# One-hot tiles of an edge sum on GpSimd and ScalarE, a zeroing in pieces, and a normalisation on ScalarE

## The chip, the cores and the metric

The kernel runs on one core of a Trainium2 chip. A core has five engines that work beside one another: TensorE (matrix products, results in PSUM), VectorE, ScalarE, GpSimd and SyncE (here it issues DMAs). Each has a sequencer that reads its instructions, does register arithmetic, waits on semaphores and hands work to the engine. The metric is the device time of one execution in microseconds.

## The reference, cut to what matters

The layer adds three terms to the node features: an attention layer over 200000 edges, a linear-attention mixer over all 12500 nodes, and then a feed-forward layer of experts on the normalised sum. The change touches the weighted sum of the edges and the normalisation that follows it:

```python
ex = jnp.exp(alpha - amax[dst])
denom = jax.ops.segment_sum(ex, dst, num_segments=n)
attn = ex / jnp.maximum(denom[dst], 1e-10)
out = jax.ops.segment_sum(h_src * attn[..., None], dst, num_segments=n)   # 8 heads of 32
...
x = x + gnn + mix            # then: x + ffn(layernorm(x))
```

`dst` is sorted, and denser at low node numbers.

## The kernel before, in words

Everything is float32 in the stages of interest. The nodes are 98 windows of 128 (`NW`), the edges 392 groups of 512 (`GT` = 4 tiles of 128). By the time of the sums the rows `h[src]` of all edges lie gathered in HBM (`d_g`), and `ex` (a weight per edge and head) and the sums `acc` (98 windows of 256 columns and 8 denominators) lie in SBUF.

**Sums** (`edge_sums`, L1558). A program of 492 steps (`STEPS`), made earlier from `dst`: step s treats edge group `g_int[s]` against node window `w_int[s]`. Since `dst` is sorted, a step goes on either to the next group or to the next window; a group that spans two windows is treated twice. In a step
- VectorE writes four one-hot tiles `mm` of 128 x 128 (L1617): element (edge, j) is 1 where `j + 128 * window == dst[edge]`;
- VectorE writes `x` (L1625): the group's 4 x 256 gathered columns times the edge's weight per head; ScalarE copies the 4 x 8 weights themselves beside them (L1640);
- TensorE adds up four products `mm.T @ x` of 264 columns in a PSUM bank (L1655; each is two records, since a float32 product is two instructions);
- VectorE adds the bank to `acc[window]`, two steps later (L1610).

`mm` and `x` have two buffers, PSUM has four (`UE`). The group and window numbers are data, so each of VectorE's and ScalarE's steps loads them from SBUF into a register (L1614, L1606, L1637). `run` (L62) writes the first 12 steps out and loops over the rest, 12 steps a turn. SyncE fetches the groups, 528 KB each, into four buffers (L1592), in order: before group g it waits until group g-2 has landed (L1583) and until the scaling has read group g-4 (L1591). Before all this VectorE zeroes `acc` with one memset (L1602).

**Update** (`node_update`, L1663). 14 blocks of 7 tiles (`BL`). Per block VectorE divides by the denominators (`divide`, L1722), GpSimd adds the other terms (L1764), VectorE takes the statistics of each row (L386, L402), GpSimd makes `1/sqrt(var + eps)` with a power (`pool_close`, L408 and L409), and one block later VectorE normalises the seven tiles into `xf` (`normal`, L1740). TensorE sums the tile's columns and transposes it (L1794, L1797), ScalarE copies the transpose out of PSUM (L1777), and SyncE stores it (L1691). VectorE's order is: divide of the next block, statistics of this one, normalising of the one before. `Link` (L84) chains instructions of one engine by a semaphore; `sem_inc` on `hold` and `pool_hold` carries a wait on the sequencer.

The order of work on each engine is as written; the engines are joined by semaphores alone.

## Time and profile before

| | us |
|---|---|
| median of 3 runs | 4891.74 (4889.82 to 4892.05) |
| profiled execution, its own time | 4880.73 |
| its span | 4879.3 |
| sums, from the memset to the last addition | 2812.1 to 3978.8 |
| update | 3979.2 to 4154.3 |

The span is the time from the first to the last instruction of one execution. Over it TensorE is busy 80%, VectorE 79%, GpSimd 42%, ScalarE 34%; its mean granted TensorE clock is 0.886. The page cuts the span into 40 slices of 122 us; the sums are slices 24 to 32 or so. "Idle before, <-" in a row names what ended an idle time; "issue" is time in which the engine waited for nothing that the profile shows. An engine name with a q (DVEq) is its sequencer. DVE is VectorE, ACT ScalarE, POOL GpSimd, SPq SyncE's queue, PEld TensorE's weight load.

### The profile page before, as it was taken

Reading aid. Unit: us, or ns where it says so; the run is one execution under the profiler, and the core shown is the slowest. Engines: PE = TensorE matmul, PEld = TensorE weight load, DVE = VectorE, ACT = ScalarE, POOL = GpSimd, SP = SyncE. Lnnn points to the kernel's source line nnn. Section 1 sums busy time; section 2 is a strip of 40 time slices with the busy share of each in tenths; the row PEclk is TensorE's granted clock in tenths of the full one; section 3 lists DMA queues with packets and bytes.
Section 4 is the critical chain, followed back from the end, with each engine's and each line's share of the span. In section 5 each row is a group of like instructions: output and inputs, shape, how many; then the busy total and the mean of one; then the engine's idle time right before and its main releaser. Section 6 shows DMA issues by size and latency. Waiting matters only on the chain. (4 is left out here: it accounts for less than half of the span.)

```text
span 4879.3 us, 91841 instructions
## 1 busy us (share of the span) xinstructions
PE 3895.4 (80%) x19784; PEld 2733.1 (56%) x19784; DVE 3864.5 (79%) x8125; ACT 1638.3 (34%) x4513; POOL 2041.1 (42%) x2276
## 2 busy tenths in 40 slices
PE   5997766657888888888777268888888877799999
PEld 4886655523444443444333145666666657688887
DVE  5664777678988888989897989999999999344444
ACT  2332222245655555656565400000000002222222
POOL 3555677767776767676773000000000026122212
PEclk8998788779988888988897589999999985899999
DMA  4667788879998989899896056766655544111111
GB/s 164 234 205 243 236 302 276 282 253 320 292 316 268 321 275 308 293 299 302 290 316 220 0 175 207 207 198 191 181 174 169 162 133 144 60 39 38 36 39 37
DMA packets 449763, 1000.74 MB, mean 205 GB/s; under 512 B 84834, under 2 KB 294046, under 8 KB 449094
## 3 DMA queue, kind: packets, MB, share of 16 engines
q1 hardware_dynamic: 373602, 785.22, 48.2%
q0 software_dynamic: 75312, 212.14, 14.8%
q8 instruction: 96, 1.57, 0.1%
q14 instruction: 189, 1.55, 0.1%
q10 hardware_dynamic: 564, 0.26, 0.0%
HBM read 670.18 MB, written 327.22 MB: 204 GB/s over the span
## 5 line engine op out<-in xcount | busy, mean ns | idle before, releaser
L1215 POOL DMA_INDIRECT edge_ex<-d_h,score_sring x1225 | 1166.2, 952 | 462.2 <-issue 438.3
L1655 PE MATMUL sum_p_o<-sum_x,sum_mm 128*128 128x264 f32 x3936 | 997.3, 397 | 174.9 <-DVE sum_x L1625 156.2
L1655 PEld LDWEIGHTS sum_p_o<-sum_x,sum_mm 128*128 128x128 f32 x3936 | 708.4, 190 | 463.9 <-issue 367.3
L1381 PE MATMUL score_p_hd<-score_hw,score_mt 128*128 128x264 bf16 x4704 | 766.6, 306 | 209.0 <-ACT score_pr L1314 203.2
L1240 DVE TENSOR_TENSOR score_pr<-score_rel,score_p_hd 128x512 f32<-128x512 f32 x980 | 669.6, 683 | 131.0 <-PE score_p_hd L1381 57.1
L1381 PEld LDWEIGHTS score_p_hd<-score_hw,score_mt 128*128 128x128 bf16 x4704 | 435.5, 105 | 510.2 <-issue 253.4
L1308 ACT ACTIVATE score_rel<-score_p_enc 128x512 f32<-128x512 f32 x980 | 585.2, 598 | 202.6 <-PE score_p_enc L1370 199.0
L1764 POOL TENSOR_TENSOR acc_acc<-acc_acc,edge_ex 128x256 f32 (+1 forms) x98 | 78.8, 836 | 1363.2 <-DVE acc_acc L1722 1363.2
L1625 DVE TENSOR_TENSOR sum_x<-sum_hg,edge_ex 128x1024 f32 x492 | 599.2, 1218 | 5.5 <-SPq L1583 3.2
L1247 DVE TENSOR_REDUCE score_red<-score_pr 128x16 f32<-128x528 f32 x784 | 544.6, 695 | 0.0
L1370 PE MATMUL score_p_enc<-score_ew,score_ea 36*128 36x256 bf16 x1960 | 418.1, 297 | 118.9 <-DVE score_mt L1232 58.2
L1640 ACT COPY sum_x<-edge_ex 128x32 f32 x492 | 107.1, 218 | 1060.6 <-PE sum_p_o L1655 1059.0
L1617 DVE SCALAR_TENSOR_TENSOR sum_mm<-all_jrow,edge_w_node,sum_dst 128x512 f32<-128x512 f32 x492 | 369.5, 751 | 40.9 <-issue 29.4
L1980 PE MATMUL ffn_p_f<-ffn_xT,edge_ex 128*128 128x256 f32 x1568 | 348.6, 381 | 17.4 <-DMA ffn_xT<-d_xfT 17.4
L2017 ACT ACTIVATE edge_ex<-ffn_p_f,acc_b 128x256 f32<-128x256 f32 x392 | 185.4, 473 | 483.2 <-PE ffn_p_f L1980 483.2
L1970 PE MATMUL ffn_p_y<-edge_ex 128*128 128x256 f32 x1568 | 346.3, 379 | 0.0
L972 POOL DMA_INDIRECT edge_ex<-d_h,mix_sring x294 | 294.1, 1000 | 108.1 <-issue 87.0
L1980 PEld LDWEIGHTS ffn_p_f<-ffn_xT,edge_ex 128*128 128x128 f32 x1568 | 299.4, 191 | 58.6 <-DMA ffn_xT<-d_xfT 17.5
L1370 PEld LDWEIGHTS score_p_enc<-score_ew,score_ea 36*128 36x128 bf16 x1960 | 111.6, 97 | 386.1 <-issue 281.3
L1314 ACT COPY score_pr<-score_p_hd 128x16 f32<-128x16 f32 x980 | 182.2, 186 | 420.7 <-DVE score_pr L1240 409.6
L1970 PEld LDWEIGHTS ffn_p_y<-edge_ex 128*128 128x128 f32 x1568 | 297.9, 190 | 40.5
L1333 ACT CAST score_dl<-score_dl 128x512 bf16<-128x512 uint8 x490 | 304.8, 622 | 20.1 <-DMA score_dl<-d_loc 19.9
(262 smaller groups left out, 5205.7 us busy)
## 6 DMA issues: line engine op xcount, KB each, us to landing
sum_hg<-d_g SPq DMA_DIRECT2D x392, 528.0 KB, 3.6
d_g<-edge_ex SPq DMA_DIRECT2D x217, 924.0 KB, 12.4
score_hw<-d_hw SPq DMA_DIRECT2D x392, 198.0 KB
score_dl<-d_loc SPq DMA_DIRECT2D x98, 320.0 KB
edge_ex<-d_h,score_sring POOLq DMA_INDIRECT x1225
d_hw<-node_hsp SPq DMA_DIRECT2D x14, 1386.0 KB, 7.7
score_hwx<-d_hw SPq DMA_DIRECT2D x98, 198.0 KB
node_x<-in_x SPq DMA_DIRECT2D x16, 896.0 KB, 5.9
```

The source lines that it names most:

```text
L1215: nc.gpsimd.indirect_dma_start(hg[:, k, j, :], None, t["d_h"][:, :], bass.IndirectOffsetOnAxis(sring[:, k, j:j + 1], 0)).then_inc(gat[k], 16)
L1240: nc.vector.tensor_tensor(pr[:, v, :, :, 0:D], rel[:, v, :].rearrange("p (k h d) -> p k h d", k=2, d=D), p_hd[:, v, :, H:CX].rearrange("p ...
L1247: nc.vector.tensor_reduce(o[:, u % 2, k * 2 * H:(k + 1) * 2 * H], pr[:, v, :, :, :].rearrange("p k h d -> p (k h) d"), AX.X, ALU.add).then ...
L1308: nc.scalar.activation(rel[:, v, :], p_enc[:, v, :], ACT.Relu).then_inc(rel_s, 1)
L1333: nc.scalar.copy(dl[:, b, o:o + W], dl8[:, b, o:o + W]).then_inc(wide_s, 1)
L1370: last = nc.tensor.matmul(p_enc[:, v, k * C:(k + 1) * C], ea[:, b, o:o + P], ew[:, :], start=True, stop=True)
L1381: last = nc.tensor.matmul(p_hd[:, v, k, 0:CX], mt[:, z, e:e + P], table, start=(part == 0), stop=(part == 2))
L1617: nc.vector.scalar_tensor_tensor(mm[:, v, :, :], r.jrow[:, None, :].broadcast_to([P, GT, P]), ph.w_node[:, bass.ds(s, 1)], dst[:, bass.ds( ...
L1625: nc.vector.tensor_tensor(x[:, v, :, 0:C].rearrange("p k (h d) -> p k h d", h=H), rows_g, eg[:, :, :, None].broadcast_to([P, GT, H, D]), A ...
L1655: last = nc.tensor.matmul(p_o[:, u, 0:CX], mm[:, v, k, :], x[:, v, k, :], start=(k == 0), stop=(k == GT - 1))
L1970: last = nc.tensor.matmul(p_y[:, u, b, :], hT[:, u, j, b * P:(b + 1) * P], q.w2[:, j // FK, j % FK, :], start=(j == 0), stop=(j == J - 1))
L1980: last = nc.tensor.matmul(p_f[:, j % 4, 0:B * P], q.w1[:, j // FK, k, (j % FK) * P:(j % FK + 1) * P], xT[:, u, k, :], start=(k == 0), stop ...
```

## The change

In the sums the one-hot tiles leave VectorE. ScalarE first computes `local = dst - 128 * window` (128 x 4; for this `w_node` changes its sign). GpSimd then compares `jrow` with a column of `local` for tiles 0 and 1. ScalarE makes tiles 2 and 3 as `relu(1 - |local - j|)`, with two Abs of 128 x 128 and one Relu of 128 x 256. `mm` gets four buffers instead of two, and TensorE waits for both makers. `acc` is zeroed in pieces: 14 windows first, and 7 more after the scaling in each of the first 12 steps. In the update ScalarE normalises: VectorE computes `shift = -mean * rstd`, and ScalarE writes `xf = rstd * x2 + shift`, two tiles ahead of its copies. GpSimd waits before closing a block until the block two back has been normalised.

```diff
-            link(V.tensor_scalar(ph.w_node[:, :], st[:, :], float(P), None, ALU.mult))
+            link(V.tensor_scalar(ph.w_node[:, :], st[:, :], float(-P), None, ALU.mult))
...
-        mm = f.sb("mm", [P, 2, GT, P])
+        mm = f.sb("mm", [P, UE, GT, P])
+        local = f.sb("local", [P, UE, GT])
+        away = f.sb("away", [P, 2, HT, P])
...
         @block.vector
         def _(dve):
-            nc.vector.memset(acc[:, :, :], 0.0).then_inc(acc_s, 1)
-            dve.wait_ge(dst_in, 16)
+            HEAD, PART = 14, 7
+            PARTS = (NW - HEAD) // PART
+            nc.vector.memset(acc[:, 0:HEAD, :], 0.0).then_inc(zero_s, 1)
 
             def add(s, u):
+                dve.wait_ge(zero_s, 1 + min(s + 1, PARTS) if isinstance(s, int) else 1 + PARTS)
                 w = dve.value_load(ph.w_int[0:1, bass.ds(s, 1)], min_val=0, max_val=NW - 1)
                 dve.wait_ge(o_s, s + 1)
-                dve.wait_ge(acc_s, s + 1)
+                if since(s, 1):
+                    dve.wait_ge(acc_s, s)
...
             def body(s, u, turn):
-                v = u % 2
                 g = dve.value_load(ph.g_int[0:1, bass.ds(s, 1)], min_val=0, max_val=G - 1)
                 if since(s, 2):
                     dve.wait_ge(o_s, s - 1)
-                nc.vector.scalar_tensor_tensor(mm[:, v, :, :], r.jrow[:, None, :].broadcast_to([P, GT, P]),
-                                               ph.w_node[:, bass.ds(s, 1)],
-                                               dst[:, bass.ds(g * GT, GT), None].broadcast_to([P, GT, P]),
-                                               ALU.add, ALU.is_equal).then_inc(m_s, 1)
                 dve.wait_ge(landed, g + 1)
...
+                if isinstance(s, int) and s < PARTS:
+                    a = HEAD + PART * s
+                    nc.vector.memset(acc[:, a:a + PART, :], 0.0).then_inc(zero_s, 1)
...
         def _(act):
             def body(s, u, turn):
                 g = act.value_load(ph.g_int[0:1, bass.ds(s, 1)], min_val=0, max_val=G - 1)
+                if since(s, UE):
+                    act.wait_ge(o_s, s - UE + 1)
+                nc.scalar.activation(local[:, u, :], dst[:, bass.ds(g * GT, GT)], ACT.Identity,
+                                     bias=ph.w_node[:, bass.ds(s, 1)]).then_inc(local_s, 1)
+                act.wait_ge(local_s, s + 1)
+                if since(s, 2):
+                    act.wait_ge(ma_s, s - 1)
+                for k in range(HT):
+                    last = nc.scalar.activation(away[:, u % 2, k, :], r.jrow[:, :], ACT.Abs, scale=-1.0,
+                                                bias=local[:, u, HT + k:HT + k + 1])
+                last.then_inc(away_s, 1)
+                act.wait_ge(away_s, s + 1)
+                nc.scalar.activation(mm[:, u, HT:GT, :], away[:, u % 2, :, :], ACT.Relu, scale=-1.0, bias=1.0).then_inc(ma_s, 1)
                 if since(s, 2):
                     act.wait_ge(o_s, s - 1)
...
+        @block.gpsimd
+        def _(pool):
+            def body(s, u, turn):
+                pool.wait_ge(local_s, s + 1)
+                pool.sem_inc(r.pool_hold, 1)
+                if since(s, UE):
+                    pool.wait_ge(o_s, s - UE + 1)
+                    pool.sem_inc(r.pool_hold, 1)
+                for k in range(HT):
+                    last = nc.gpsimd.tensor_scalar(mm[:, u, k, :], r.jrow[:, :], local[:, u, k:k + 1], None, ALU.is_equal)
+                last.then_inc(m_s, 1)
+
+            run(pool, STEPS, UE, body, times=3)
...
-            def normal(i, u):
+            def scales(i, u):
+
+
                 dve.wait_ge(rstd_s, i + 1)
                 if since(i, 2):
-                    dve.wait_ge(xTc_s, i * BL - BL)
+                    dve.wait_ge(xf_s, i * BL - BL)
                 dve.sem_inc(r.hold, 1)
                 nc.vector.tensor_copy(r.mu[:, bass.ds(i * BL, BL)], stats.mv[:, u, :, 0])
                 nc.vector.tensor_copy(r.rs[:, bass.ds(i * BL, BL)], stats.rstd[:, u, :])
-                for b in range(BL):
-                    nc.vector.tensor_scalar(xf[:, u, b, :], tile(i * BL + b), stats.mean(u, b), stats.scale(u, b),
-                                            ALU.subtract, ALU.mult).then_inc(xf_s, 1)
+                nc.vector.scalar_tensor_tensor(shift[:, u, :], stats.mv[:, u, :, 0], -1.0, stats.rstd[:, u, :],
+                                               ALU.mult, ALU.mult).then_inc(shift_s, 1)
...
                 pool.wait_ge(var_s, i + 1)
+                if since(i, 2):
+                    pool.sem_inc(r.pool_hold, 1)
+                    pool.wait_ge(xf_s, i * BL - BL)
                 stats.pool_close(Link(pool, pool_link, i, 1), u, r.power, rstd_s)
...
         @block.scalar
         def _(act):
-            def body(i, u, turn):
+            def normal(i, u, b):
+                x2 = acc[:, bass.ds(i * BL + b, 1), 0:C].rearrange("p a c -> p (a c)")
+                nc.scalar.activation(xf[:, u, b, :], x2, ACT.Identity, bias=shift[:, u, b:b + 1],
+                                     scale=stats.scale(u, b)).then_inc(xf_s, 1)
+
+            def body(i, u, turn):
+                act.wait_ge(shift_s, i + 1)
+                if not isinstance(i, int):
+                    act.sem_inc(r.act_hold, 1)
+                for b in range(2):
+                    normal(i, u, b)
                 for b in range(BL):
                     act.wait_ge(xT_s, i * BL + b + 1)
                     if b == 0 and since(i, 2):
                         act.wait_ge(stored[u], turn * 16)
                     nc.scalar.copy(xfT[:, u, :, b * P:(b + 1) * P],
                                    p_x[:, (u * BL + b) % 2, 0:C].rearrange("p (k n) -> p k n", k=KC)).then_inc(xTc_s, 1)
+                    if b + 2 < BL:
+                        normal(i, u, b + 2)
```

## Rows read from the trace of the kernel before

**Rows 1.** costliest groups of the sums: line, engine, shapes, xcount; busy us, mean ns; idle before
```profile
L1655 PE MATMUL sum_p_o<-sum_x,sum_mm 128*128 128x264 f32 x3936 | 997.3, 397 | 174.9 <-DVE sum_x L1625 156.2
...
L1625 DVE TENSOR_TENSOR sum_x<-sum_hg,edge_ex 128x1024 f32 x492 | 599.2, 1218 | 5.5 <-SPq L1583 3.2
...
L1640 ACT COPY sum_x<-edge_ex 128x32 f32 x492 | 107.1, 218 | 1060.6 <-PE sum_p_o L1655 1059.0
L1617 DVE SCALAR_TENSOR_TENSOR sum_mm<-all_jrow,edge_w_node,sum_dst 128x512 f32<-128x512 f32 x492 | 369.5, 751 | 40.9 <-issue 29.4
```

**Rows 2.** stretches: busy us of PE, PEld, DVE, ACT, POOL; clock, DMA share, GB/s
```profile
2895.00:3071.00 176.00, 145.38 (x576) 103.17 (x575) 161.77 (x216) 15.67 (x72) 0.00 (x0) 1.00 0.70 207
...
3100.00:3250.00 150.00, 132.53 (x524) 94.26 (x525) 145.59 (x198) 14.15 (x65) 0.00 (x0) 1.00 0.67 199
...
3700.00:3850.00 150.00, 132.72 (x526) 94.35 (x526) 145.74 (x197) 14.15 (x65) 0.00 (x0) 1.00 0.56 166
...
3979.00:4128.00 149.00, 94.74 (x464) 90.29 (x464) 142.51 (x407) 28.65 (x77) 94.43 (x115) 0.51 0.45 149
```

**Rows 3.** timeline of one step: start us, us, engine, line, tiles; idle before
```profile
3404.94 0.75 DVE L1617 SCALAR_TENSOR_TENSOR sum_mm<-all_jrow,edge_w_node,sum_dst 128x512 f32<-128x512 f32 x1
3405.61 1.22 DVE L1625 TENSOR_TENSOR sum_x<-sum_hg,edge_ex 128x1024 f32 x1
3406.74 0.42 DVE L1610 TENSOR_TENSOR acc_acc<-acc_acc,sum_p_o 128x264 f32 x1
...
3407.06 2.04 PE L1655 MATMUL sum_p_o<-sum_x,sum_mm 128*128 128x264 f32 x8 [0.20 <-DVE sum_x L1625]
3407.19 0.75 DVE L1617 SCALAR_TENSOR_TENSOR sum_mm<-all_jrow,edge_w_node,sum_dst 128x512 f32<-128x512 f32 x1
```

**Rows 4.** VectorE's sequencer by line: count, ns min/median/max, first and last start
```profile
L1614 DVEq TENSOR_LOAD <-edge_g_int x492: 297/301/333, 2813.4 to 3973.3; - x164
...
L1606 DVEq TENSOR_LOAD <-edge_w_int x492: 298/305/319, 2839.7 to 3976.5; - x164
...
L1617 DVEq FUSED_REGOPS  x492: 57/82/82, 2814.0 to 3973.9; - x164
```

**Rows 5.** DMA issues, 2834 to 2950, us to landing; then SyncE's waits in the sums
```profile
sum_hg<-d_g SPq DMA_DIRECT2D x44, 528.0 KB, 4.4
...
SPq L1583 <- DMA sum_hg<-d_g: 294.2, 293, 2.4
```

**Rows 6.** timeline, beginning of the sums
```profile
2812.09 21.62 DVE L1602 MEMSET acc_acc<- 128x25872 f32 x1 [11.73 <-issue]
...
2835.52 5.35 PE L1655 MATMUL sum_p_o<-sum_x,sum_mm 128*128 128x264 f32 x16 [29.57 <-DVE sum_x L1625]
```

**Rows 7.** ScalarE by line: its register load, and an activation with a bias column
```profile
L1637 ACTq TENSOR_LOAD <-edge_g_int x492: 272/278/502, 2806.6 to 3971.7; - x164
...
L1010 ACT ACTIVATE mix_hT<-mix_p_h,mix_con x196: 358/364/368, 507.1 to 977.9; 128x128 f32<-128x128 f32 x196
```

**Rows 8.** update, by line: VectorE's product and GpSimd's addition, ns min/median/max
```profile
L1722 DVE TENSOR_TENSOR acc_acc<-acc_acc,upd_den x98: 410/810/949, 3980.0 to 4124.8; 128x256 f32 x70, 128x256 f32<-128x256 f32 x28
...
L1764 POOL TENSOR_TENSOR acc_acc<-acc_acc,edge_ex x98: 712/874/913, 3985.0 to 4134.3; 128x256 f32 x84, 128x256 f32<-128x256 f32 x14
```

**Rows 9.** update: GpSimd's wait (us in total, times, longest), and its two closing lines
```profile
POOL upd_x_tmp L408 <- DVE upd_x_mv L402: 49.3, 14, 4.4
...
L408 POOL TENSOR_TENSOR upd_x_tmp<-upd_x_mv,all_power x14: 207/209/230, 3991.4 to 4136.4; 128x7 f32<-128x7 f32 x14
...
L409 POOL TENSOR_TENSOR upd_x_rstd<-upd_x_tmp,all_power x14: 1484/1574/1736, 3991.7 to 4136.6; 128x7 f32<-128x7 f32 x14
```

**Rows 10.** update: normalising by line, a late tile's copy in the timeline, transposes by line
```profile
L1740 DVE TENSOR_SCALAR upd_xf<-acc_acc,upd_x_mv,upd_x_rstd x98: 404/407/819, 4000.0 to 4140.7; 128x256 f32 x70, 128x256 f32<-128x256 f32 x28
...
4152.73 0.37 ACT L1777 COPY edge_ex<-upd_p_x 128x256 f32<-128x256 f32 x1 [0.80 <-PE upd_p_x L1797]
...
L1797 PE MATMUL upd_p_x<-all_ident,upd_xf x196: 421/438/454, 4001.3 to 4153.4; 128*128 128x128 f32 x196
```

More of the change, by code:

```diff
@@ L1558, in edge_sums @@
 def edge_sums(nc, t, r, ph, ex, acc):
+    HT = GT // 2
     with Phase(nc, "sum") as f:
@@ L1568, in edge_sums @@
         start_in = f.sem("start_in")
-        dst_in, landed, x_s, den_s, m_s, o_s, acc_s = (
-            f.sem(s) for s in ("dst_in", "landed", "x", "den", "m", "o", "acc"))
+        dst_in, landed, x_s, den_s, m_s, o_s, acc_s, zero_s, local_s, away_s, ma_s = (
+            f.sem(s) for s in ("dst_in", "landed", "x", "den", "m", "o", "acc", "zero", "local", "away", "ma"))
         block = f.block()
@@ L1641, in body @@
                                ex[:, bass.ds(g * (GT * H), GT * H)].rearrange("p (k h) -> p k h", h=H)).then_inc(den_s, 1)
+            act.wait_ge(dst_in, 16)
             run(act, STEPS, UE, body, times=3)
+        @block.gpsimd
[10 more added lines that the diff above has]
+            run(pool, STEPS, UE, body, times=3)
         @block.tensor
@@ L1647, in body @@
             def body(s, u, turn):
-                v = u % 2
                 pe.wait_ge(m_s, s + 1)
+                pe.wait_ge(ma_s, s + 1)
                 pe.wait_ge(den_s, s + 1)
@@ L1652, in body @@
                 if since(s, UE):
-                    pe.wait_ge(acc_s, s - UE + 2)
+                    pe.wait_ge(acc_s, s - UE + 1)
                 for k in range(GT):
-                    last = nc.tensor.matmul(p_o[:, u, 0:CX], mm[:, v, k, :], x[:, v, k, :],
+                    last = nc.tensor.matmul(p_o[:, u, 0:CX], mm[:, u, k, :], x[:, u % 2, k, :],
                                             start=(k == 0), stop=(k == GT - 1))
@@ L1673, in node_update @@
         stats = Stats(nc, f, "x2")
+        shift = f.sb("shift", [P, 2, BL])
         zero = f.sb("zero", [P, P])
@@ L1677, in node_update @@
         x1_in, stored = f.sems("x1_in", 2), f.sems("stored", 2)
-        mul_s, x2_s, xf_s, xT_s, xTc_s, link_s, st_link, zero_s, mean_s, var_s, rstd_s, pool_link = (
-            f.sem(s) for s in ("mul", "x2", "xf", "xT", "xTc", "link", "st_link", "zero", "mean", "var",
+        mul_s, x2_s, xf_s, xT_s, xTc_s, shift_s, link_s, st_link, zero_s, mean_s, var_s, rstd_s, pool_link = (
+            f.sem(s) for s in ("mul", "x2", "xf", "xT", "xTc", "shift", "link", "st_link", "zero", "mean", "var",
                                "rstd", "pool_link"))
@@ L1747, in body @@
                 if since(i, 1):
-                    normal(i - 1, 1 - u)
+                    scales(i - 1, 1 - u)
             divide(0, 0)
             run(dve, NB, 2, body, tail=1)
-            normal(NB - 1, (NB - 1) % 2)
+            scales(NB - 1, (NB - 1) % 2)
             dve.wait_ge(mean_s, 1)
@@ L2070, in gps_layer @@
         r.headsel, r.valid = f.sb("headsel", [P, KC * H]), f.sb("valid", [P, NW])
-        r.hold, r.pool_hold = f.sem("hold"), f.sem("pool_hold")
+        r.hold, r.pool_hold, r.act_hold = f.sem("hold"), f.sem("pool_hold"), f.sem("act_hold")
         r.xrow_in, r.mix_gat, r.score_gat = f.sem("xrow_in"), f.sems("mix_gat", GM), f.sems("score_gat", RB)
```

2 lines of the change are left out of this document (1 added, 1 removed).

## The prediction

> **What bounds the kernel now.** I read the page's 40 slices first: VectorE is at 8 to 9 tenths from slice 11 to slice 33, and the change touches slices 23 to 33, the sums (2812 to 3979 us) and the update (to about 4154). Then the costliest groups: in the sums VectorE has three operations per step, 492 steps each [rows 1]. Then the table of stretches. It shows two regimes in the sums [rows 2]: until about 3071 us a step takes longer and the transfers run at 207 GB/s; from 3100 on every stretch of 150 us has 525 matmul records of 8 per step, so 65.6 steps, 2.287 us each, while GB/s falls from 199 to 166. So the first regime is set by the transfers, the second by a compute engine.
>
> Which one, the timeline of one step says [rows 3]. VectorE starts the one-hot tiles at 3404.94, the scaled rows at 3405.61, the addition at 3406.74 and the next one-hot tiles at 3407.19: 2.25 us a round, no idle row in it. TensorE needs 2.04 us and waits 0.20 for sum_x. But look at how the three join. The scaling starts 0.08 before the tiles end (3404.94 + 0.75 = 3405.69); after the addition (3406.74 + 0.42 = 3407.16) the next tiles start 0.03 late. An engine with work in its queue overlaps, so here it waits for its sequencer. Each step the sequencer loads two registers from SBUF, 0.301 and 0.305 us [rows 4], with the register arithmetic behind each, the waits and the addresses of three instructions. I read the step as a full sequencer, with the engine only 0.1 us behind it.
>
> In the first regime two transfers of 528 KB are in flight at most: transfer g is issued only when g-2 has landed, and landing takes 4.4 us early on [rows 5], and SyncE waited 294 us in all for landings. With some 0.8 us of SyncE's own work in front (a register load and its arithmetic), (4.4 + 0.8)/2 = 2.6 us per group: 207 GB/s x 2.6 us is one group of 0.54 MB, which agrees.
>
> **The change, part by part.**
>
> *Zeroing in pieces.* One memset of 21.6 us holds VectorE until 2833.7 and TensorE until 2835.5 [rows 6]. Now 14 of 98 windows are zeroed ahead: 21.6 x 14/98 = 3.1 us. The first scaling can start about 2815.5; the first group had landed by then, as nothing waited for it later. The other 18.5 us go into the first 12 steps, 1.54 us each; scaling 1.14 + zeroing 1.5 + addition 0.42 make 3.05 us against 2.5 (the 30 us stretches of before). So 18.5 earlier, 12 x 0.5 lost, of which the transfers that gather meanwhile give back a part: **-16 us** (bounds 0 and -22).
>
> *One-hot tiles leave VectorE.* 751 ns of engine time go [rows 1], 0.67 in the round. If the engine set the step it would fall to 2.25 - 0.67 = 1.58. If the sequencer does, only its part falls: the tiles' address arithmetic, 82 ns [rows 4], and two hand-overs of some 35 ns each, about 0.15; both register loads stay. The added wait for the zeroing is a constant one and rides on an instruction that is there. Bounds of the new VectorE round therefore 1.58 and 2.29 (no gain: the new waits eat it), value taken 2.13 with the loop's share, since the rounds join late as shown.
> The other rounds of a step, each to be compared with it:
> - TensorE: 2.04 for 8 matmuls, the last 0.39 long, so (2.04 - 0.39)/7 = 0.236 apart, 1.9 us when fed without a break.
> - Round trip with two x buffers: scaling 1.22, to TensorE 0.23 (3406.83 to 3407.06), matmuls 2.04, back to VectorE and through its sequencer some 0.45: 3.94 for two steps, 1.97.
> - ScalarE, in series in the loop, since I take it that a wait on a register's value stops its sequencer: register load 0.278 [rows 7] with its arithmetic some 0.6, addresses 0.2, the 128x4 shift 0.28 (between the 0.218 of a 128x32 copy [rows 1] and the 0.364 of a 128x128 activation with a bias column), its semaphore 0.1, two 128x128 Abs 2 x 0.36, semaphore 0.05, the count column's addresses 0.1: about 2.05. The Relu and the 0.218 copy lie beside the next register load. Bounds 1.6 (the sequencer runs ahead) and 2.4 (it stops at every wait and the operations take 0.1 more each).
> - GpSimd: two 128x128 compares. No row has one. Nearest rows: a 128x7 operation with two inputs, 0.209 [rows 9], and 128x256 with two inputs, 0.712 at least [rows 8]; half-way, 0.46 each, 0.92 and waits 0.3: 1.2. It works up to three steps ahead (four buffers), and only has to finish before TensorE asks.
> VectorE's sequencer and ScalarE's chain end within 0.1 of each other; two such rounds coupled give a little more than the larger: **2.15 us a step**. From 3100 to 3978.7 there are 384 steps. Per 150 us: 65.6 x 2.15 = 141, 9 saved. But the transfers' 2.6 per group allow in the first stretch (199 GB/s, 55 groups) only 143.8, 6 saved, and cap the second at about the 9. In all 6 + 9 x 4.86 = **-50 us**. The stretch before 3071 gains nothing: it stays with the transfers. What is late next is then the register loads again.
>
> One rule of the Trainium skill speaks against this part. The trace first: in the update VectorE's 128x256 product of two SBUF tiles takes 0.410 at least and 0.810 in the median, GpSimd's addition beside it 0.712 and 0.874 [rows 8]: they hinder each other. The Trainium skill, SBUF — State Buffer, section Who interferes with whom, says that a VectorE instruction with two SBUF inputs and a GpSimd instruction that reads SBUF exclude one another for their whole length. By that rule the trace agrees in kind, but two such that take turns came about 0.87 apart, less than 0.41 + 0.71. The scaling reads two SBUF tiles, so by the rule, as an estimate, a step needs 1.218 + 2 x 0.46 = 2.14, just hidden; B below is what it does with dearer compares.
> Another: the Trainium skill, ScalarE: Activation LUTs, section What ACT_TABLE_LOAD costs, gives about 280 ns + 0.833 ns per element with a bias column, 387 ns for 128 elements, where the nearest row (from PSUM) has 364. By it, as an estimate, the ScalarE chain would be 2.1.
>
> *Update: ScalarE normalises.* VectorE is busy 142.5 of 149 us there [rows 2], in which about 12.8 of the 14 blocks of 7 tiles pass, 11.6 us each. The 7 normalising operations, 0.407 each, or 0.819 where one meets GpSimd [rows 10], overlapping by some 0.08, 2.7 us together, leave it; one small operation (some 0.16) comes. GpSimd waited 49.3/14 = 3.5 us per block for VectorE [rows 9]; its own round becomes 7 x 0.8 for the additions, 1.4 until the statistics are there (the last sample, 0.4, the seven aggregates, 0.6, and hand-overs), 0.3 + 1.57 for closing: 8.9 us. TensorE takes 0.80 + 0.37 = 1.17 per tile at half clock (1.2 GHz, granted 0.51 in this stretch), 8.2 per block [rows 2, 10]. Between blocks ScalarE now has the last copy (0.37), then a normalising of some 0.5 (the copy of 256 elements takes 0.37, the bias and scale columns add to it), and hand-overs of 0.3, so about 1.15 without TensorE. That is 9.35 per block, more than 8.9. TensorE transposed from 4001.3 to 4153.8 [rows 10], with the first tile's other matmuls 153 us; it becomes 98 x 1.174 + 13 x 1.15 = 130: **-23 us** (bounds -5, if ScalarE's normalising falls into each tile's path, and -33, if GpSimd's 8.9 sets it all). The wait of GpSimd for xf two blocks back is met 2 us before, and behind it stand only the closing and the next additions.
>
> **Sum.** -16 - 50 - 23 = -89. The profiled execution took 4880.7 (span 4879.3 and 1.4 around it): 4792. The median of the runs is 11 us above it: 4891.7 - 89 = **4803 us**.
>
> **Rivals.**
> - *A: the sequencer was not the bound.* Then the step falls to the round trip, 2.0. For: VectorE's row of the step has no idle time. Against: the late join. Steps save 19 per 150 us, but 2.6 per group caps the first two stretches at 6 and 11: 17 + 19 x 3.86 = 90. Total -129: 4763. Chance 0.17.
> - *B, slower: the shared port.* Each scaling (1.218) and both compares follow one another with nothing beside. Decides when a compare takes over 0.585 (1.218 + 2 x 0.585 = 2.39, where 384 x 0.10 eats the 39 us of the other parts). For: GpSimd's 7-element power takes 1.574 [rows 9], so size does not set its price, and the upper row is 0.712. At 0.62, 2.46 a step: 384 x 0.17 = +66, less 39: +27, 4919. Against: the hindrance in the rows is between operations that both read two SBUF tiles; the addition reads PSUM, and in its 0.42 us a compare should pass. Chance 0.16.
> - *C: the step does not move* (ScalarE's chain at 2.3, or the new waits): -39 alone or less, 4853 to 4890. Chance 0.17, of which 0.07 within 0.2%.
> - The forecast, 4780 to 4835 by its own bounds (step 2.08 to 2.22): 0.50.
>
> **Chances.** A measurement here tells about 0.2%, 10 us. Faster: 0.50 + 0.17 + 0.10 = 0.77; same 0.07; slower 0.16. Range 4755 to 4880: it takes in A and most of C.
>
> **What would show it.** Right: from the middle of the sums 8 matmuls every 2.15 us, VectorE idle 0.5 us a step put down to issue, first matmul about 2817, transfers at 205 GB/s until about 3200, update blocks 9.3 us apart. Wrong: scaling operations far above 1218 ns or compares above 0.6 (B); steps of 2.0 (A); TensorE waiting for sum_mm, written by ScalarE (C); an activation table load in the sums; update blocks set by GpSimd.

## The result, and the profile after

The changed kernel takes 4834.0 us (median of 4 runs, 4827.6 to 4836.7) against 4890.8 (4 runs, 4889.2 to 4892.1): a ratio of 0.9882, 95% interval 0.987 to 0.9894. It is 57 us faster; the forecast was 89. The profiled execution took 4836.7, its span 4835.4. The stretches, as [rows 2] (us; busy us and records of PE, PEld, DVE, ACT, POOL; clock, DMA share, GB/s):

```profile
2895.00:3071.00 176.00, 143.84 (x568) 102.03 (x568) 111.44 (x143) 112.58 (x354) 132.47 (x143) 1.00 0.70 206
3100.00:3250.00 150.00, 133.69 (x529) 94.82 (x528) 103.55 (x132) 102.58 (x330) 111.10 (x133) 1.00 0.69 205
3700.00:3850.00 150.00, 142.34 (x563) 100.70 (x562) 110.02 (x142) 107.53 (x352) 103.94 (x141) 1.00 0.59 176
3942.00:4091.00 149.00, 112.22 (x510) 97.39 (x511) 103.05 (x365) 74.77 (x170) 95.82 (x126) 0.51 0.47 156
```

At eight matmul records a step, 563 in 150 us are 2.13 us a step where 526 were 2.28. The "steady step" below is the mean distance of VectorE's scalings from the 300th to the 480th: 2.287 us before, 2.134 after. But the first stretch has no more records than before, and the second hardly more: 529 against 524, still 205 GB/s. The transfers set the pace for longer than forecast. Counted in stretches of 12 steps between the starts of VectorE's scalings, before takes 29.4, 31.3, 31.6, 28.6, 31.3, 29.0, 28.2 and then 27.4 each; after takes 39.6, 29.7, 31.8, 28.8, 30.3, 30.1, 28.0, 28.4, 27.8, 28.2, 26.4, 27.4, 28.0, 26.6, 26.8, 27.2 and only then 25.6 to 25.8 each. The groups of the sums that answer to [rows 1], idle time behind the second bar:

```profile
L1689 PE MATMUL sum_p_o<-sum_x,sum_mm 128*128 128x264 f32 x3936 | 998.4, 397 | 118.4 <-DVE sum_x L1628 64.7 <-ACT sum_x L1659 21.7 <-ACT sum_mm L1656 6.4
L1674 POOL TENSOR_SCALAR sum_mm<-all_jrow,sum_local 128x128 f32<-128x128 f32 x984 | 780.3, 803 | 519.0 <-ACT sum_local L1646 516.2 <-issue 2.2
...
L1628 DVE TENSOR_TENSOR sum_x<-sum_hg,edge_ex 128x1024 f32 x492 | 604.0, 1228 | 318.2 <-issue 167.5 <-SPq L1588 150.2 <-PE sum_p_o L1689 0.5
L1652 ACT ACTIVATE sum_away<-all_jrow,sum_local 128x128 f32<-128x128 f32 x984 | 341.4, 394 | 19.0
...
L1646 ACT ACTIVATE sum_local<-sum_dst,edge_w_node 128x4 f32 x492 | 146.3, 297 | 267.2 <-issue 259.4 <-DMA sum_dst<-in_dst_col 7.7
```

VectorE is now idle 318 us ahead of its scalings (before: 5.5, and 40.9 ahead of its one-hot tiles), half of it "issue", half waiting for a landing. A GpSimd compare takes 803 ns in the mean; by line its median is 603 and its longest 3023. Beside none of VectorE's instructions it takes 0.60 (70 compares, 597 to 607 ns); what makes it longer is shown below. The timeline of one late step, as [rows 3]:

```profile
3500.53 1.23 DVE L1628 TENSOR_TENSOR sum_x<-sum_hg,edge_ex 128x1024 f32 x1 [0.52 <-issue]
3500.74 0.30 ACT L1646 ACTIVATE sum_local<-sum_dst,edge_w_node 128x4 f32 x1 [0.54 <-issue]
3501.07 0.69 ACT L1652 ACTIVATE sum_away<-all_jrow,sum_local 128x128 f32<-128x128 f32 x2
3501.34 1.47 POOL L1674 TENSOR_SCALAR sum_mm<-all_jrow,sum_local 128x128 f32<-128x128 f32 x2 [0.61 <-ACT sum_local L1646]
3501.67 0.42 DVE L1618 TENSOR_TENSOR acc_acc<-acc_acc,sum_p_o 128x264 f32 x1
3501.80 0.42 ACT L1656 ACTIVATE sum_mm<-sum_away 128x256 f32<-128x256 f32 x1
3501.98 1.63 PEld L1689 LDWEIGHTS sum_p_o<-sum_x,sum_mm 128*128 128x128 f32 x8 [0.45 <-issue]
3502.12 0.20 ACT L1659 COPY sum_x<-edge_ex 128x32 f32 x1
3502.62 1.22 DVE L1628 TENSOR_TENSOR sum_x<-sum_hg,edge_ex 128x1024 f32 x1 [0.52 <-issue]
```

All four compute engines have idle time in it. VectorE's sequencer has not. Its records from 3500 to 3860 us (register loads, arithmetic, waits) follow one another with at most 0.09 us between them, but for two places in each turn of the loop; in the kernel before it is the same.

The two compares take 1.47 where 1.2 were their own. One by one:

```profile
3500.12 0.60 POOL L1674 TENSOR_SCALAR sum_mm<-all_jrow,sum_local 128x128 f32<-128x128 f32 x1
3501.34 0.89 POOL L1674 TENSOR_SCALAR sum_mm<-all_jrow,sum_local 128x128 f32<-128x128 f32 x1 [0.61 <-ACT sum_local L1646]
3502.21 0.60 POOL L1674 TENSOR_SCALAR sum_mm<-all_jrow,sum_local 128x128 f32<-128x128 f32 x1
```

The first and the third are under way when a scaling starts (3500.53, 3502.62) and take 0.60. The second begins inside a scaling (3500.53 to 3501.76) and ends 0.47 behind it. This holds for the whole trace from step 12 on. The 447 compares that begin inside a scaling end 0.39 to 0.57 us behind its end, 0.47 in the median, however early they began. The 408 that began at least 0.07 us ahead of a scaling take 0.60, and the scaling keeps its 1.23. So VectorE's scaling holds up a compare that comes after it and not one that is under way, and no compare lengthens a scaling.

Where the 57 us come from. Between the last softmax matmul (ends 2805.95 before, 2824.65 after) and the last addition (3978.8, 3942.0) lie 1172.8 and 1117.3 us: 55.5 less. The update's matmuls span 174.7 and 167.6: 7 less. The stretch of 2806 or 2825 before them has the same work in both; in the fourteen profiles of this study it ends anywhere from 2806 to 2826, in no order that follows the edits, so it is put down to the spread between executions, and the profile of before is at its short end.

### The profile page after: what moved, and what is told of

Read it like the earlier page. It is cut to its first block and busy times, and to the rows that moved or that the text cites. A ratio compares the mean times of both kernels' runs of the same rounds, so it can differ in the third digit from the quotient of the medians.

```text
span 4835.4 us, 97233 instructions
## 1 busy us (share of the span) xinstructions
PE 3897.6 (81%) x19784; PEld 2727.6 (56%) x19784; DVE 3488.7 (72%) x7561; ACT 2342.0 (48%) x6579; POOL 2819.2 (58%) x3260
## 5 line engine op out<-in xcount | busy, mean ns | idle before, releaser
L1674 POOL TENSOR_SCALAR sum_mm<-all_jrow,sum_local 128x128 f32<-128x128 f32 x984 | 780.3, 803 | 519.0 <-ACT sum_local L1646 516.2
L2049 POOL TENSOR_TENSOR ffn_o<-ffn_o,acc_acc 128x256 f32<-128x256 f32 x98 | 75.5, 789 | 545.8 <-DVE ffn_o L2101 545.8
L1652 ACT ACTIVATE sum_away<-all_jrow,sum_local 128x128 f32<-128x128 f32 x984 | 341.4, 394 | 19.0
```

Of the source, the lines that this page charges most:

```text
L1652: last = nc.scalar.activation(away[:, u % 2, k, :], r.jrow[:, :], ACT.Abs, scale=-1.0, bias=local[:, u, HT + k:HT + k + 1])
L1674: last = nc.gpsimd.tensor_scalar(mm[:, u, k, :], r.jrow[:, :], local[:, u, k:k + 1], None, ALU.is_equal)
```

## The experiments

Medians in us; beside each, before on the same chip. "S" is the time from the last softmax matmul to the last addition, "U" that of the update's matmuls (before: 1172.8 and 174.7; after: 1117.3 and 167.6), both in the profiled execution.

### The change in parts

**e1, the update alone** (the changed `node_update` in the kernel before).

> The kernel before with the change's update alone (ScalarE normalises; sums as before). Theory: the update gains what the two traces showed between the end of the sums and the last transpose, 175.1 to 168.0 us, so about -7 us in all (4884). Rival 1: the forecast's term of -23 us holds and something behind it in the changed kernel hid it: 4868. Rival 2: the score stage before the sums, which took 1638 us in the profile of the changed kernel and 1621 in that of before, is slower by the change itself; then it should be near 1638 here too if the update's extra semaphore or buffers cause it, and anywhere from 1620 to 1640 if it only varies from run to run.

4882.8 (before 4889.1), ratio 0.9988 (0.9977 to 0.9998). S 1172.7, U 167.7. The update is worth 6 to 7 us, not 23, and nothing hid it. The first stretch ended at 2820.9.

**e2, the sums alone** (the kernel after with `node_update` of before).

> The changed kernel with the update of before (one-hot tiles on GpSimd and ScalarE, zeroing in pieces, VectorE normalises). Theory: parts add up, so -50 us against before (4841), of which the steady step gives (2.287 - 2.133) x 300 steps = 46; steady step 2.13 us. Rival: the update's part is worth more when the sums have changed, then less than -45 here.

4834.8, ratio 0.9889 (0.9873 to 0.9906): S 1121.4, steady step 2.134. 54 here and 6 in e1 against 57 for both: the parts add up within the spread.

**e3, the zeroing alone**, in the kernel before.

```diff
-            nc.vector.memset(acc[:, :, :], 0.0).then_inc(acc_s, 1)
+            nc.vector.memset(acc[:, 0:HEAD, :], 0.0).then_inc(zero_s, 1)
...
+                if isinstance(s, int) and s < PARTS:
+                    nc.vector.memset(acc[:, a:a + PART, :], 0.0).then_inc(zero_s, 1)
```

> The kernel before with only the zeroing in pieces (14 windows first, 7 more in each of the first 12 steps). My forecast said -16 us (4875). Rival from the trace of after, where the first 12 steps took 39.6 us against 29.4 and the transfers set the pace to about step 190: the earlier start brings forward only a stretch that the transfers bound, so the gain is (start 18.5 earlier) minus (first 12 steps 10 longer) = -8 us, and -5 to -10 by the total; in this kernel VectorE also makes the one-hot tiles, so the first steps take 0.75 x 12 = 9 us longer still, unless they wait for transfers anyway.

4890.6, ratio 0.9998 (0.9988 to 1.0008): nothing. The first scaling comes 10.0 us behind the softmax instead of 28.2, and the first 12 steps take 47.3 us instead of 29.4: 18.2 gained, 17.9 lost. VectorE in its first steps:

```profile
2829.41 1.21 DVE L1629 TENSOR_TENSOR sum_x<-sum_hg,edge_ex 128x1024 f32 x1
2830.95 1.60 DVE L1633 MEMSET acc_acc<- 128x1848 f32 x1 [0.33 <-issue]
2832.47 0.63 DVE L1621 SCALAR_TENSOR_TENSOR sum_mm<-all_jrow,edge_w_node,sum_dst 128x512 f32<-128x512 f32 x1
2833.01 1.21 DVE L1629 TENSOR_TENSOR sum_x<-sum_hg,edge_ex 128x1024 f32 x1
```

Zeroing moved into steps that VectorE itself bounds is only moved. S is even 4.6 longer: the steady step became 2.302 with the constant wait that comes with the pieces; which of its parts did that was not tried.

**e7, the changed kernel with one memset** (`HEAD = NW`).

> The changed kernel with one memset of all 98 windows ahead of the sums, as before the change. The zeroing alone on the kernel before gave nothing. Theory: here it is worth the earlier start less the longer first steps, 18.0 - 10.2 = 8 us, and the transfers, which gather during a late start, take part of it back; so this kernel is 0 to 8 us slower than the changed one. Rival: the forecast's term of 16 us, because GpSimd and ScalarE use the earlier start.

4837.3 (before 4889.6), ratio 0.9891 (0.9875 to 0.9908), S 1129.9. Start and first 12 steps: 27.7 and 29.7 where after has 10.2 and 39.6, so pieces bring 7.6 here, with VectorE free of the one-hot tiles. S says 13 and the medians 3; the 8 of the stretches lies between, and no closer can it be told.

### What sets the step

**e4, a tiny one-hot instruction** in the kernel before (`mm` is zeroed once ahead of the sums; most of each tile stays zero).

```diff
-                nc.vector.scalar_tensor_tensor(mm[:, v, :, :], r.jrow[:, None, :].broadcast_to([P, GT, P]),
+                nc.vector.scalar_tensor_tensor(mm[:, v, :, 0:8], r.jrow[:, None, 0:8].broadcast_to([P, GT, 8]),
```

> The kernel before, where VectorE's one-hot instruction writes 8 of each tile's 128 columns only (the rest stays zero, so the sums are incomplete). Its engine time falls from 0.75 to about 0.1 us, its waits, addresses and registers stay. Theory (sequencer): the steady step stays at 2.23 to 2.29 us and the time within 15 us of before. Rival (VectorE's engine is the bound): the step falls to the round trip of about 2.0 us, 384 x 0.28 = 100 us faster, less what the transfers cap, some -80.

4895.0 (before 4889.1), ratio 1.001 (0.9998 to 1.0021). The instruction takes 252 ns, 0.5 less than before, and the step stays at 2.288:

```profile
3500.24 0.25 DVE L1619 SCALAR_TENSOR_TENSOR sum_mm<-all_jrow,edge_w_node,sum_dst 128x32 f32<-128x32 f32 x1 [0.25 <-issue]
3500.66 1.22 DVE L1627 TENSOR_TENSOR sum_x<-sum_hg,edge_ex 128x1024 f32 x1 [0.17 <-issue]
3501.80 0.42 DVE L1612 TENSOR_TENSOR acc_acc<-acc_acc,sum_p_o 128x264 f32 x1
3502.48 0.25 DVE L1619 SCALAR_TENSOR_TENSOR sum_mm<-all_jrow,edge_w_node,sum_dst 128x32 f32<-128x32 f32 x1 [0.25 <-issue]
```

0.42 of the 0.50 us taken out came back as idle time put down to issue, the rest as less overlap. The same 0.50 also left the path from VectorE over TensorE back to VectorE, so that was not the bound either. The kernel before was bound by VectorE's sequencer, as read from the late join in [rows 3]: its records show no gap above 0.08 us inside a turn, in e4 as in before. The change gained by issuing an instruction less, not by the 751 ns.

**e5, the changed kernel without the window load.**

```diff
-                w = dve.value_load(ph.w_int[0:1, bass.ds(s, 1)], min_val=0, max_val=NW - 1)
+                w = u
```

> The changed kernel, where VectorE does not load the window number of a step but adds to windows 0 to 3 in turn (so the sums are wrong). This takes one register load, its address arithmetic and its range check, some 0.55 us, out of VectorE's sequencer per step. Theory: VectorE's sequencer sets the changed kernel's 2.13 us, and ScalarE's chain is next at about 2.05, so the steady step falls to 2.05 to 2.10 and the time by 10 to 25 us against the changed kernel. Rival: VectorE alone is the bound and ScalarE is not next; then the step falls to the round trip, 1.97. Second rival: ScalarE's chain already sets 2.13; then nothing moves.

4823.8 (before 4889.6), ratio 0.987 (0.9853 to 0.9886), S 1114.1, steady step 2.129. The median is 10 us under after, but S only 3, and the intervals of the two ratios overlap. The second rival's number came, but not for its reason: VectorE's sequencer now stands waiting for 145 of the 360 us. GpSimd's column (the last before the clock) tells why:

```profile
3500.00:3650.00 150.00, 144.20 (x565) 101.34 (x564) 110.00 (x142) 108.16 (x353) 150.00 (x143) 1.00 0.63 189
```

150.00 busy of 150: a compare is under way at every moment, two per step, though two alone take 1.2 us; 150/143 = 1.05 us in the mean. Nearly half of them begin inside a scaling, and early in it:

```profile
3500.89 1.22 DVE L1628 TENSOR_TENSOR sum_x<-sum_hg,edge_ex 128x1024 f32 x1 [0.56 <-PE sum_p_o L1689]
3501.01 1.57 POOL L1674 TENSOR_SCALAR sum_mm<-all_jrow,sum_local 128x128 f32<-128x128 f32 x1
...
3503.06 1.23 DVE L1628 TENSOR_TENSOR sum_x<-sum_hg,edge_ex 128x1024 f32 x1 [0.61 <-PE sum_p_o L1689]
3503.14 1.62 POOL L1674 TENSOR_SCALAR sum_mm<-all_jrow,sum_local 128x128 f32<-128x128 f32 x1
```

Such a compare takes 1.53 us in the median here and 0.95 in after, where it begins later in the scaling.

**e9, the same with one compare** (`for k in range(1, HT)` on GpSimd).

> As the kernel without the window load, and GpSimd makes only tile 1 of each step; tile 0 stays zero (so the sums are wrong twice over). In the trace of the kernel without the window load the first matmul of a step starts 0.05 us behind GpSimd's second compare, and a compare that begins beside a scaling ends about 0.5 us after it: the two compares (0.6 us alone) wait for VectorE's scaling (1.225). Theory: GpSimd against VectorE's scaling is the second bound at 2.13; with one compare it goes, and the step falls to 1.93 to 2.03 (round trip or ScalarE). Rival: the round trip with two x buffers or ScalarE's chain already takes 2.13; then the step stays at 2.10 to 2.13.

4783.8 (before 4887.9), ratio 0.9784 (0.9766 to 0.9801), S 1075.4, steady step 1.974.

```profile
3500.00:3650.00 150.00, 145.47 (x610) 109.46 (x609) 118.62 (x153) 114.70 (x379) 46.56 (x76) 1.00 0.68 202
```

So ScalarE's chain and the round trip fit into 1.97. After's 2.134 is VectorE's full sequencer, and right behind it, at 2.129, stand the compares that scalings hold up. Whether fewer compares alone would move after was not tried.

### Transfers and the update

**e6, three transfers in flight** (`LAG = 3`).

> The changed kernel with three transfers of gathered rows in flight instead of two (LAG 3, four buffers as before). In the changed kernel the 12-step stretches are longer than 25.6 us until about step 190, 42 us in all over the steady pace. Theory: the number in flight sets that pace ((4.4 + 0.8)/2 per group), so with three the stretch falls to the steady pace of 2.13 a step at once and the time falls by 20 to 35 us against the changed kernel. Rival: the rate of the memory is the limit (the transfers take longer the more there are, the share of busy DMA stays at 0.7 or rises little), and less than 8 us is gained.

4836.9 (before 4889.6), ratio 0.9894 (0.9877 to 0.991). Early the theory is right in direction, 27.5 us per 12 steps instead of 28 to 32. Late it costs more: 26.9 instead of 25.6. Over the first 192 steps 17 us are gained, over the other 300 some 32 lost, and S is 1132.4, 15 above after; of that the medians show 3.

```profile
2895.00:3071.00 176.00, 156.81 (x620) 111.34 (x621) 120.70 (x156) 121.74 (x387) 137.20 (x156) 1.00 0.74 222
3700.00:3850.00 150.00, 136.07 (x538) 96.38 (x537) 105.24 (x136) 104.72 (x336) 112.41 (x135) 1.00 0.57 168
```

VectorE waited 278 us for SyncE's signal (150 in after). One late step, with SyncE's report of a landing at 3705.41, between the second line and the third:

```profile
3703.53 1.22 DVE L1628 TENSOR_TENSOR sum_x<-sum_hg,edge_ex 128x1024 f32 x1 [1.01 <-SPq L1588]
3704.93 0.33 SPq L1597 DMA_DIRECT2D sum_hg<-d_g  x1
3705.76 1.23 DVE L1628 TENSOR_TENSOR sum_x<-sum_hg,edge_ex 128x1024 f32 x1 [0.67 <-SPq L1588]
```

SyncE waits for the scaling that has just ended (3704.75), issues, and only then tells of a landing, and that frees the very next scaling, 1.01 us behind the last (1.27 at the turn of the loop). Gaps of 1.0 and more stand in 124 of 280 late steps, in after in 29.

The reason is in the kernel, and the text ahead of the prediction has it wrong. SyncE waits for `start[g - R + 1]`, and `start[g]` is g + 1 + the window of the group's last edge (L288), the number of steps *through* group g. So before group g it waits until group g-3 has been scaled, not g-4, in both kernels: three of the four buffers are in use. With three transfers in flight that ties each scaling to the report behind the one before. A wait for the right group was not run, so e6 says little of what three in flight are worth.

**e8, normalising across the block's border.** ScalarE's tiles 0 and 1 of the next block go behind its copies of tiles 5 and 6.

```diff
                     if b + 2 < BL:
                         normal(i, u, b + 2)
+                    elif not isinstance(i, int) or i + 1 < NB:
+                        if b + 2 == BL:
+                            act.wait_ge(shift_s, i + 2)
+                            act.sem_inc(r.act_hold, 1)
+                        normal(i + 1, 1 - u, b + 2 - BL)
```

> The changed kernel, where ScalarE normalises the first two tiles of the next block of the update behind the copies of tiles 5 and 6 of this one, not after the last copy. Theory: a block takes 10.5 us, of which 7 x 1.287 = 9.0 are TensorE's own tiles at half clock and 1.45 is the gap at the block's border; so the gap goes, blocks are 9.0 to 9.3 us apart, and the update is 15 to 19 us shorter. Rival: GpSimd's wait for the normalising of two blocks back and its round (7 x 0.68 for the additions, 1.9 for the closing, its waits) set 10.5; then the blocks stay above 10.2 and it gains under 5.

4809.7, ratio 0.984 (0.9823 to 0.9856), S 1116.9, U 151.2. The border between two blocks in after was

```profile
4045.07 0.34 POOL L408 TENSOR_TENSOR upd_x_tmp<-upd_x_mv,all_power 128x7 f32<-128x7 f32 x1 [3.67 <-ACT upd_xf L1813]
...
4045.99 0.67 PE L1848 MATMUL upd_p_x<-all_ident,upd_xf 128*128 128x128 f32 x2
4046.70 0.37 ACT L1826 COPY edge_ex<-upd_p_x 128x256 f32<-128x256 f32 x1 [1.03 <-PE upd_p_x L1848]
4047.21 1.09 ACT L1813 ACTIVATE upd_xf<-acc_acc,upd_shift,upd_x_rstd 128x256 f32 x2
4048.03 1.01 PE L1845 MATMUL upd_p_m<-all_valid,upd_xf 128*128 x4 [1.37 <-ACT upd_xf L1813]
```

and most of its 1.37 us on TensorE are gone: U is 16.4 us less, 13 borders at 1.26. The median fell by 24; the other 8 lie outside S and U, in the spread. GpSimd's wait for `upd_xf` (3.67 in the first line), which the change added, went with it, from 38.9 us in 11 blocks to 4.0 in 2, since ScalarE normalises earlier. So e8 does not show by itself that this wait was no bound; but ScalarE in after waited for `shift` at the first block alone, so GpSimd's closing came in time at every other.

**e10, one word per step, and SyncE's load ahead**, on top of e8.

```diff
+            link(V.scalar_tensor_tensor(ph.w_int[:, 2:count], wc[:, 0:count - 2], 512.0, gs[:, 2:count], ALU.mult, ALU.add))
...
-                g = dve.value_load(ph.g_int[0:1, bass.ds(s, 1)], min_val=0, max_val=G - 1)
+                gw = dve.value_load(ph.w_int[0:1, bass.ds(s, 1)], min_val=0, max_val=512 * NW - 1)
+                g = (gw & 511).with_bounds(min_val=0, max_val=G - 1)
...
+                w = (gw >> 9).with_bounds(min_val=0, max_val=NW - 1)
```

> The whole function, on top of the update of e8: VectorE loads one word per step that holds the group and the window of two steps back, and SyncE loads its register before it waits for the landing, not behind it. Theory, read by stretch: in the steady sums GpSimd's compares keep the step at 2.13, as they did without the window load; early, a group's transfer is issued some 0.5 us sooner behind a landing, (4.4 + 0.3)/2 = 2.35 us per group where it was 2.6 and more, so the 12-step stretches after the first fall from 29.5 to 27 and the total by 20 to 35 us against e8 (4775 to 4790). Rival: the memory's rate sets the early pace (the share of busy DMA is 0.7 already), then the stretches stay above 29 and the time at 4805.

**4749.5** (4746.5 to 4752.2; before 4887.9), ratio 0.9708 (0.9692 to 0.9724): the best of all, 2.9% under before and 1.8% under the change by the ratios (0.9708/0.9882 = 0.982). S 1055.2, U 151.3.

```profile
2889.00:3065.00 176.00, 160.97 (x644) 115.64 (x643) 127.00 (x161) 124.58 (x402) 138.31 (x161) 1.00 0.77 232
```

644 records against 568, at 232 GB/s: 26.4 us per 12 steps. Neither 207 GB/s nor a DMA share of 0.70 was the memory's limit; it was SyncE's register load (262 to 457 ns) with its arithmetic, between a landing and the next issue. From landing to issue pass 0.23 us in the median of the early groups, in after 0.89, and a group takes 2.32 us instead of 2.64.

The run changes VectorE's load as well, but that is not what did it: e5 and e9 take VectorE's window load out and leave SyncE as it was, and their steps 12 to 96 take 206.6 and 205.6 us as in after (207.1), against 183.5 here. Of the 62 us that S lost against after, the first 192 steps gave 42.

The steady step fell to 2.067, against my expectation of 2.13: with two compares left, GpSimd's full 150 of 150 did not come back (114.7 in the same stretch). A compare that begins inside a scaling takes 0.74 us in the median here, 1.53 in e5, since it begins later in it. So what the compares cost hangs on when they begin, and 2.129 is no fixed price of two. Also, VectorE waited for SyncE's report 35 times between 3550 and 3850 us in e5 and 4 times here; which of the two gave the 0.06 was not separated.

**e11, VectorE makes tile 0, ahead of the scaling; e12, behind the addition for the next step,** with 32 windows zeroed first.

```diff
+                dve.wait_ge(local_s, s + 1)
+                nc.vector.tensor_scalar(mm[:, u, 0, :], r.jrow[:, :], local[:, u, 0:1], None, ALU.is_equal)
```

> As the kernel with the one word per step, and VectorE makes tile 0 of a step, GpSimd only tile 1. Theory: with the register load gone VectorE has the sequencer time for it, the exclusive use of the port falls from 1.225 + 2 x 0.6 to 1.225 + 0.6, and the steady step to 1.95 to 2.03; over 300 steps 30 to 50 us less than the kernel with both tiles on GpSimd, less what the transfers cap. Rival: the port is not it, VectorE's extra instruction only lengthens its round, and the step stays at 2.13 or grows.

> The whole function. As e11, but VectorE makes tile 0 one step ahead, behind the addition, where it stood in front of the scaling and so in the round trip; and 32 windows are zeroed first, then 6 more in each of 11 steps, since in e10 VectorE was idle from the end of the first memset to the first landing, 4.1 us. Theory, by stretch: the exclusive compares are down to one, the round trip has nothing new in it, so the steady step is 1.97 to 2.03 against 2.064 in e10 and 2.079 in e11; the first 12 steps take 36 us where they took 39.7; in all 15 to 30 us less than e10, 4720 to 4735. Rival: VectorE's own round is now the bound (1.225 + 0.287 + 0.42 = 1.93 and hand-overs, with the register load beside it), the step stays at 2.06 or above, and only the 3 to 4 us of the start are gained.

e11 4760.5, ratio 0.9729 (0.9713 to 0.9746), step 2.080; e12 4752.2 (before 4879.5), ratio 0.9732 (0.9715 to 0.9749), step 2.075. Both theories of 1.97 to 2.03 are wrong. The step of the rivals came (in e11 it is a little under the 2.13 named), so the tile on VectorE brings nothing. VectorE in e12:

```profile
3501.58 0.42 DVE L1622 TENSOR_TENSOR acc_acc<-acc_acc,sum_p_o 128x264 f32 x1
3501.92 0.29 DVE L1645 TENSOR_SCALAR sum_mm<-all_jrow,sum_local 128x128 f32<-128x128 f32 x1
3502.44 1.23 DVE L1633 TENSOR_TENSOR sum_x<-sum_hg,edge_ex 128x1024 f32 x1 [0.23 <-issue]
```

A step inside a turn of the loop takes 2.00, the turn itself adds about 0.9 per 12 steps. VectorE idles 0.23 to issue again, but its sequencer is not full: it waits 86 of 360 us, most often (142 times, 0.32 us each) between the wait for ScalarE's `local` and the register load behind it. At 3501.14 the load starts 0.04 behind the end of ScalarE's shift (3501.10). So the tile ties VectorE's step to ScalarE's; that taking this wait away would shorten the step was not tested. The larger first memset did bring its 2.5 us (first 12 steps 37.2, not 39.7).

## Why the prediction was right, and where its sizes were off

4834 lies in the stated range and just inside the forecast's own bounds of 4780 to 4835; all three terms were forecast larger than they are.

- **The bound of before** was VectorE's sequencer, shown by e4 and by its records without a gap. The forecast step of 2.15 was measured as 2.134, with VectorE idle 0.52 a step to "issue", as named.
- **The term of the one-hot tiles** was -50. Measured: 55.5 less some 8 for the zeroing, -47. The late step saved a little more than forecast, the transfers took that back: the step of the forecast from 3100 on holds only from about step 190. Its "6 of 9 saved" in the stretch 3100 to 3250 were 5 records, 1.4 us. The rate of 207 GB/s was read rightly as two in flight with SyncE's work between (taken as 0.8, measured 0.89); e10 shows it.
- **The term of the zeroing** was -16, and is -8 in the changed kernel (e7) and 0 in the kernel before (e3). The start came 18.0 earlier for 18.5 forecast, but by luck. The first group had not landed, as the forecast took it: VectorE waited 5.57 us for it. Against that the short memset began 1.5 us behind the softmax, where the long one begins 6.1 behind it, in before and in e7; why is not shown. Mis-sized was the cost of the first steps: 3.05 us each forecast, 39.6/12 = 3.30 measured, since a memset of 7 windows took 1.60 with 0.33 of issue before it, and the transfers gave nothing back.
- **The term of the update** was -23 and is -7; e1 shows it alone. The block is 10.5 us, not 9.35. The forecast took the tile's 1.17 us over from before, and there it is right: transposes are 1.173 apart inside every block, as these copies of ScalarE show.

```profile
4051.39 0.37 ACT L1777 COPY edge_ex<-upd_p_x 128x256 f32<-128x256 f32 x1 [0.80 <-PE upd_p_x L1797]
4052.57 0.37 ACT L1777 COPY edge_ex<-upd_p_x 128x256 f32<-128x256 f32 x1 [0.80 <-PE upd_p_x L1797]
```

The change itself made the tile dearer. ScalarE's copies in the middle of a block of after:

```profile
4038.98 0.37 ACT L1826 COPY edge_ex<-upd_p_x 128x256 f32<-128x256 f32 x1 [1.30 <-PE upd_p_x L1848]
...
4040.15 0.37 ACT L1826 COPY edge_ex<-upd_p_x 128x256 f32<-128x256 f32 x1 [0.30 <-PE upd_p_x L1848]
...
4041.55 0.37 ACT L1826 COPY edge_ex<-upd_p_x 128x256 f32<-128x256 f32 x1 [0.53 <-PE upd_p_x L1848]
...
4042.73 0.37 ACT L1826 COPY edge_ex<-upd_p_x 128x256 f32<-128x256 f32 x1 [0.30 <-PE upd_p_x L1848]
...
4044.13 0.37 ACT L1826 COPY edge_ex<-upd_p_x 128x256 f32<-128x256 f32 x1 [0.53 <-PE upd_p_x L1848]
```

They alternate, 1.17 and 1.40 apart, 1.29 in the mean (5.15/4), and so in e1 and e8. TensorE's weight loads show why:

```profile
4039.97 0.93 PEld L1845 LDWEIGHTS upd_p_m<-all_valid,upd_xf 128*128 128x128 f32 x4 [0.26 <-issue]
...
4041.15 0.93 PEld L1845 LDWEIGHTS upd_p_m<-all_valid,upd_xf 128*128 128x128 f32 x4
...
4042.55 0.93 PEld L1845 LDWEIGHTS upd_p_m<-all_valid,upd_xf 128*128 128x128 f32 x4 [0.26 <-issue]
```

Ahead of every second tile the weight load stands idle for 0.26 us. Each load begins some 0.13 behind the end of ScalarE's normalising of its tile (4039.85, 4041.02, 4042.42). ScalarE normalises a tile (0.60) behind its copy of the tile two back, and the copy waits for that tile's transposes. From those transposes to the load of the tile two on pass 1.03 us, from there to its own transposes 1.54, for two tiles 2.57: 1.29 each. So TensorE at half clock (0.51, the level of 1.2 GHz) was the bound inside the block in before, at 1.17, but in after it is this round over ScalarE, as read from the trace; no run took the normalising out of the round. The forecast had it as its lower bound of -5, "if ScalarE's normalising falls into each tile's path", and gave the tile nothing of it. 98 tiles at 0.115 are 11 us. The rest is the border, 1.15 in the forecast and 1.47 from transpose to transpose: 13 x 0.32 = 4. GpSimd's wait for `upd_xf`, which the forecast took as met, was 38.9 us in 11 of 14 blocks.
- **Rival B**'s condition was met: a compare takes 0.603 alone, above the 0.585 from which it was to decide (I had taken 0.46, half-way between rows of other operations). Yet the step is 2.13 and not 2.43. B had scaling and compares follow one another with nothing beside. Half of that is so: a compare that begins inside a scaling ends 0.47 behind it. The other half is not: a compare that began 0.07 us or more ahead of a scaling runs on beside it for up to 0.53 us, and neither takes longer. The Trainium skill, SBUF — State Buffer, section Who interferes with whom, has a VectorE instruction with two SBUF inputs contend with a GpSimd one that reads SBUF, and calls the port pair that they share an exclusive lock. The trace agrees for the compare that comes second, and shows no such lock on the scaling that comes second. The mechanism is real, as GpSimd's 150 of 150 in e5 and the gain of e9 show. In after it was a second bound right behind the first, where I gave it a price and not a rank, and its price goes by the moment at which the compare begins.
- **Rival A** is refuted by e4, **C** by the steady step. The ScalarE chain of 2.05 was too long, though its parts were taken too short: they measured 0.297 for the shift (0.28 taken) and 0.394 an Abs (0.36), and with less around it the step went to 1.97. For the Abs the Trainium skill, ScalarE: Activation LUTs, section What ACT_TABLE_LOAD costs, came nearer with its 387 ns than my row did.
- Of the miss of 32 us some 27 are in the trace (8 zeroing, 16 update, 3 one-hot tiles); the rest is within the spread of the part before the sums, which a single profile cannot settle.

## What to carry to other kernels

When an engine's row has no gap but its instructions join a few hundredths late, look at its sequencer: list its records, and if they have no gap either, count what it does per step; shrinking the instruction (e4) tests that in one run. When one bound goes, rank what is behind it. Here VectorE's register loads stood at 2.134 us a step and the compares held up by scalings at 2.129; taking away the first alone moved nearly nothing (e5), both gave 1.974 (e9). A price per tile holds only while the tile's round trip stays as it was: add the new work to the trip (transposes, copy, normalising, next load) before comparing it with an engine's own time. And read what a wait counts: `start[g - R + 1]` looks like "four buffers" and leaves three.

## What the runs showed of the hardware that was not expected

- A register load from SBUF takes 0.30 us on VectorE and 0.27 on SyncE. With arithmetic (0.19) and range check behind it, it holds VectorE's sequencer for 0.59 us, more than the engine needs for the addition whose window it finds (0.42). Moved on SyncE from behind a landing to ahead of it, it raised the early transfer rate from 206 to 232 GB/s.
- A GpSimd compare of 128x128 with a pointer column takes 0.60 us. One that begins inside VectorE's scaling (two inputs in SBUF) ends 0.47 us behind the scaling's end; one that began 0.07 us earlier or more is not held, and the scaling is never longer for it. VectorE's additions, which read PSUM, hold none (29 compares beside an addition alone: 602 to 604 ns). Nor does a memset of 7 windows (22 compares beside one alone: 598 to 605 ns).
- Among the first four compares of after one took 3.02 us, across a memset and a scaling, and in e7 one took 19.83, to 0.39 behind the second scaling after the long memset, although two compares ahead of it ran beside the same memset in 0.60. Why these are held through a memset is not shown.
- Three transfers in flight were slower late than two, by the order of waits on the queue that reports them and by a wait for one group too many.
